# Reordering the end of a deformable-patch, attention and soft-MoE kernel: last turn, last weight chunk, final pairs and stores

**Trace summary.** One profiled execution on the slowest core, in us unless ns is written; L12 is line 12 of the kernel. 1 busy time (PEld: TensorE's weight loads), 2 busy tenths in 40 slices (PEclk: granted clock), 3 DMA queues, 4 the chain that ended last, 5 costly groups with the idle time before them and its releaser, 6 DMA issues.

```text
span 483.7 us, 9272 instructions
## 1 busy us (share of the span) xinstructions
PE 419.8 (87%) x3570; PEld 297.5 (62%) x3570; DVE 237.0 (49%) x485; ACT 159.0 (33%) x470; POOL 152.9 (32%) x320
## 2 busy tenths in 40 slices
PE   6998897998799599999999978899978768777895
PEld 3546564867486399999999964455534434334552
DVE  0187997799983638777776650112111111111353
ACT  1076102054012525766666672221211111102122
POOL 0047775777750326445454340000000000000042
PEclk9999998899999679999999985999998989989955
DMA  8972043720023699000020050799999999999134
GB/s 266 370 237 67 1 164 131 266 99 3 2 100 91 225 427 410 9 3 1 1 100 1 1 196 1 295 407 422 423 421 421 422 423 421 421 423 422 76 110 121
DMA packets 27231, 101.58 MB, mean 210 GB/s; under 512 B 4527, under 2 KB 15793, under 8 KB 18353
## 3 DMA queue, kind: packets, MB, share of 16 engines
q1 hardware_dynamic: 25457, 100.81, 53.6%
q0 software_dynamic: 1728, 0.16, 0.7%
HBM read 92.25 MB, written 8.70 MB: 209 GB/s over the span
## 4 chain that ended last, share of the span: by engine, by line
PE 61%; DVE 13%; DMA 13%; ACT 5%; SPq 3%; issue 3%; POOL 0%; POOLq 0%; DVEq 0%; ACTq 0%
DMA arena<-weights 13%; DVE arena L752 8%; PE psum L515 5%; PE psum L630 5%; PE psum L437 5%; PE psum L525 5%; PE psum L653 4%; PE psum L419 4%; PE psum L609 4%; PE psum L445 4%; PE psum L407 3%; SPq L386 3%; DVE psum L749 3%; PE psum L696 3%; PE psum L564 3%
## 5 line engine op out<-in xcount | busy, mean ns | idle before, releaser
L419 PE MATMUL psum<-arena 128*128 128x128 f32 x540 | 64.9, 281 | 13.5 <-DVE arena L752 9.9
L419 PEld LDWEIGHTS psum<-arena 128*128 128x128 f32 x540 | 62.1, 151 | 18.6 <-DVE arena L752 12.0
L752 DVE TENSOR_TENSOR arena<-arena,psum 128x2304 f32<-128x2304 f32 x27 | 68.9, 2553 | 7.5 <-PE psum L419 6.7
L1265 POOL TENSOR_TENSOR arena<-arena 113x192 f32<-113x192 f32 x16 | 9.4, 590 | 181.5 <-ACT arena L1066 181.5
L883 DVE COPY arena<-psum 128x192 f32<-128x192 f32 x16 | 5.7, 358 | 121.5 <-PE psum L653 121.5
L609 PE MATMUL psum<-arena 128*32 128x384 f32 (+1 forms) x384 | 37.9, 464 | 21.2 <-issue 19.5
L1054 ACT ACTIVATE arena<-psum 128x768 f32<-128x768 f32 x16 | 13.0, 811 | 122.3 <-PE psum L630 122.3
L630 PE MATMUL psum<-arena 128*32 128x384 f32 x512 | 52.7, 530 | 0.0
L653 PE MATMUL psum<-arena 128*32 128x192 f32 x768 | 35.6, 327 | 4.1 <-DMA arena<-weights 4.1
L630 PEld LDWEIGHTS psum<-arena 128*32 128x32 f32 x512 | 19.7, 117 | 26.3 <-issue 26.3
L653 PEld LDWEIGHTS psum<-arena 128*32 128x32 f32 x768 | 27.0, 110 | 10.9 <-issue 6.2
(11 more groups left out here) (156 smaller groups left out, 742.8 us busy)
## 6 DMA issues: line engine op xcount, KB each, us to landing
arena<-weights SPq DMA_DIRECT2D x64, 1152.0 KB, 24.9
far_d<-arena SPq DMA_DIRECT2D x3, 1152.0 KB, 8.6
arena<-far_d SPq DMA_DIRECT2D x3, 1152.0 KB, 5.4
arena<-x_halo SPq DMA_DIRECT2D x2, 1296.0 KB, 11.4
arena<-x_cols SPq DMA_DIRECT2D x2, 1152.0 KB, 7.7
off_d<-arena SPq DMA_DIRECT2D x3, 768.0 KB, 4.5
out<-arena SPq DMA_DIRECT2D x3, 672.0 KB, 4.2
arena<-txt SPq DMA_DIRECT2D x1, 1848.0 KB
```

What stands on the lines that cost most here:

```text
L419: last = nc.tensor.matmul(acc[:, 128 * n:128 * n + 128], piece(c, wt, slice(128 * half, 128 * half + 128)), ident, is_transpose=True, star ...
L752: nc.vector.tensor_tensor(pixels(prod_v[:, n % PRODS]), window(ck, i, j), bcast_c(tap_w), ALU.mult).then_inc(prod_v_done, 1)
```

**Starting point.**

- median of 3 executions: 486.94 us (485.88 to 489.27)
- the profiled execution, its own time: 485.76 us
- its span in the trace: 483.7 us
- PE busy: 419.8 us (87% of the span)
- DVE, ACT, POOL busy: 237.0, 159.0, 152.9 us
- mean granted TensorE clock: 0.927

**Task.**

```python
sl = _l2_normalize(slots) * scale[:, None]
logits = jnp.einsum('sd,btd->bst', sl, tok)
dispatch_w = jax.nn.softmax(logits, axis=-1)
combine_w = jax.nn.softmax(logits, axis=-2)
y = jnp.einsum('btd,bst->bsd', xn, dispatch_w)
y = jnp.einsum('sio,bsi->bso', fc1_weight, y) + fc1_bias
y = jax.nn.gelu(y, approximate=False)
y = jnp.einsum('sio,bsi->bso', fc2_weight, y) + fc2_bias
out = jnp.einsum('bsd,bst->btd', y, combine_w)
...
h = h + _L0_ffn_ref(_layernorm(h, axis=-1), ...)
```

**Patch.**

- PE: `turn(15)` stands ahead of `down(14)`; `g1T` has two buffers, and VectorE's copies are reordered to match.
- The last chunk of weights comes in two transfers, blocks 0 to 3 and 4 to 5, and the last half of `down(15)` waits for the second ahead of block 4.
- `keep_going` issues 3 and then 4 matmuls of 128 by 128, whose result nobody reads, after `down(15)` and after `turn_back(15)`.
- The final pairs use four banks for the gathers in place of two. Four gathers go first, then two combines and two gathers in turn. `pair_y` and the scaled part now lie in buffers that were `g1` and `g1T`.
- Even pairs are copied by VectorE, odd ones by ScalarE. The adds run three pairs behind. For the last pair VectorE adds both images.
- Nine stores of 1 or 2 pairs in place of five; the last token row of the first 14 pairs is stored after pair 14, and that of the last two pairs goes with their own stores.

```diff
--- before.py
+++ after.py
@@ -53,7 +53,9 @@
 SAMP_CUT = (0, 4, 8, 12, KC * HT)
 PIECES = len(SAMP_CUT) - 1
 CONSTS = 7
-STORE_CUT = (0, 4, 8, 12, 14, 16)
+STORE_CUT = (0, 2, 4, 6, 8, 10, 12, 14, 15, 16)
+DEEP, PAIRS = 2, 4
+LAST_CUT, EARLY = 4, 14
 HB = B // 2
 PE_TURN = {"back_to_tokens": -2.75, "normed_transpose": 1.00, "project_queries": 1.90, "project_values": 2.10, "scores": 2.75, "attend": 3.30,
            "mixture_transpose": 4.70, "logits": 5.05, "slots_transpose": 5.90, "weights_transpose": 6.65, "dispatch": 6.95}
@@ -198,9 +200,10 @@
         region(ffn_at, KEEP + SHARED)
         yT = carve(DC, 2, HB, 2, SLOTS)
         g1 = carve(128, 1, FF)
-        g1T = carve(128, 1, FT, 128)
+        g1T = carve(128, 2, FT, 128)
         y2 = carve(128, 2, D)
-        pair_y = carve(2 * SLOTS, 4, D)
+        pair_y = g1.rearrange("p a (r d) -> p (a r) d", d=D)
+        out_part = g1T[0:TOK, 0].rearrange("p j n -> p (j n)").rearrange("p (r d) -> p r d", d=D)
 
         psum = ctx.enter_context(nc.psum_tensor("psum", [128, 8 * 512], f32))
         bank = lambda n: psum[:, 512 * n:512 * n + 512]
@@ -230,9 +233,10 @@
         h1T_ps = psum[:, 2048:2048 + FT * 128]
         y2_ps = bank(6)[:, 0:D]
         yT_ps = bank(7)[0:DC, 0:256].rearrange("p (j n) -> p j n", j=2)
-        pair_ps = [bank(n)[:, 0:D] for n in (2, 3)]
-
-        fin_ps = [(bank(6)[0:TOK, 0:D], bank(0)[0:TOK, 0:D]), (bank(7)[0:TOK, 0:D], bank(1)[0:TOK, 0:D])]
+        pair_ps = [bank(n)[:, 0:D] for n in (2, 3, 4, 5)]
+
+        fin_ps = [[bank(n)[0:TOK, 0:D] for n in pair] for pair in ((6, 0), (7, 1))]
+        warm_ps = bank(0)[:, 0:128]
 
         def sem(name):
             return ctx.enter_context(nc.semaphore(name))
@@ -241,6 +245,7 @@
         ld_x, ld_first = [sem(f"ld_x{ck}") for ck in range(HT)], [sem(f"ld_first{k}") for k in range(KC)]
         ld_w, ld_qk, ld_cols, ld_const = sem("ld_w"), sem("ld_qk"), [sem("ld_cols2"), sem("ld_cols1")], sem("ld_const")
         ld_txt, ld_slots = sem("ld_txt"), sem("ld_slots")
+        ld_rest = sem("ld_rest")
         ld_ring, ld_bias = [sem(f"ld_ring{r}") for r in range(RING)], sem("ld_bias")
 
         off_done, off_taken, abs_done, off_checked = sem("off_done"), sem("off_taken"), sem("abs_done"), sem("off_checked")
@@ -267,7 +272,8 @@
 
         y_cleared = sem("y_cleared")
         fc1_done, gelu_done, h1T_done, h1T_taken, fc2_done, y2_done = (sem(n) for n in ("fc1_done", "gelu_done", "h1T_done", "h1T_taken", "fc2_done", "y2_done"))
-        yT_done, yT_taken, pair_done, pair_taken = sem("yT_done"), sem("yT_taken"), sem("pair_done"), sem("pair_taken")
+        yT_done, yT_taken, pair_done = sem("yT_done"), sem("yT_taken"), sem("pair_done")
+        pair_taken = [sem("pair_taken0"), sem("pair_taken1")]
         fin_done, out_done, stored = sem("fin_done"), sem("out_done"), sem("stored")
         rsum2_done, out_scaled, out_added = sem("rsum2_done"), sem("out_scaled"), sem("out_added")
 
@@ -383,7 +389,13 @@
                 if n >= RING:
                     kind, pair = user_of[n - RING]
                     sp.wait_ge(fc1_done if kind == "up" else fc2_done, pair // 2 + 1)
-                sp.dma_start(ring[r], weights[n]).then_inc(ld_ring[r], 16)
+                if n < CHUNKS - 1:
+                    sp.dma_start(ring[r], weights[n]).then_inc(ld_ring[r], 16)
+                    return
+
+                parts = weights[n].rearrange("p (i j d) -> p i j d", i=2, d=D)
+                sp.dma_start(down_w[r][:, :, 0:LAST_CUT], parts[:, :, 0:LAST_CUT]).then_inc(ld_ring[r], 16)
+                sp.dma_start(down_w[r][:, :, LAST_CUT:FT], parts[:, :, LAST_CUT:FT]).then_inc(ld_rest, 16)
 
             sp.wait_ge(patches, 1)
             sp.dma_start(bias1, fc1_b).then_inc(ld_bias, 16)
@@ -392,10 +404,11 @@
                 load_chunk(n)
             for lo, hi in zip(STORE_CUT[:-1], STORE_CUT[1:]):
                 sp.wait_ge(out_done, hi)
-                sp.wait_ge(out_added, hi)
-                sp.dma_start(out[2 * lo:2 * hi, 0:TOK - 1].rearrange("b t d -> t b d"), h[0:TOK - 1, 2 * lo:2 * hi, :]).then_inc(stored, 16)
-
-            sp.dma_start(out[:, TOK - 1:TOK].rearrange("b t d -> t b d"), h[TOK - 1:TOK]).then_inc(stored, 16)
+                sp.wait_ge(out_added, min(hi, HB - 1))
+                rows = TOK - 1 if hi <= EARLY else TOK
+                sp.dma_start(out[2 * lo:2 * hi, 0:rows].rearrange("b t d -> t b d"), h[0:rows, 2 * lo:2 * hi, :]).then_inc(stored, 16)
+                if hi == EARLY:
+                    sp.dma_start(out[0:2 * hi, TOK - 1:TOK].rearrange("b t d -> t b d"), h[TOK - 1:TOK, 0:2 * hi, :]).then_inc(stored, 16)
             sp.wait_ge(stored, 16 * len(STORE_CUT))
 
         @block.tensor
@@ -648,9 +661,11 @@
                     for a in sorted({i // 2 for i in slots}):
                         wait_chunk("down", 2 * q + a)
                     for j in range(FT):
+                        if MS * q + slots[-1] == SLOTS - 1 and j == LAST_CUT:
+                            pe.wait_ge(ld_rest, 16)
                         for i in slots:
                             w = down_w[chunk_of["down", 2 * q + i // 2] % RING]
-                            last = nc.tensor.matmul(y2_ps[32 * i:32 * i + 32, :], g1T[:, 0, j, 32 * i:32 * i + 32], w[:, i % 2, j, :],
+                            last = nc.tensor.matmul(y2_ps[32 * i:32 * i + 32, :], g1T[:, q % 2, j, 32 * i:32 * i + 32], w[:, i % 2, j, :],
                                                     start=False, stop=(j == FT - 1), tile_position=(0, 32 * i), skip_group_check=True)
                 last.then_inc(fc2_done, 1)
 
@@ -665,42 +680,53 @@
 
             pe.wait_ge(ld_bias, 32)
             pe.wait_ge(y_cleared, 1)
-            for q in range(MG + 1):
+            def keep_going(n):
+                for _ in range(n):
+                    nc.tensor.matmul(warm_ps, ident, ident, start=True, stop=True)
+
+            for q in range(MG):
                 if q:
                     turn(q - 1)
-                if q < MG:
-                    up(q)
+                up(q)
                 if q >= 2:
                     turn_back(q - 2)
+                if q == MG - 1:
+                    turn(q)
                 if q:
                     down(q - 1)
+            turn_back(MG - 2)
+            down(MG - 1)
+            keep_going(3)
             turn_back(MG - 1)
-
+            keep_going(4)
             pe.wait_ge(yT_taken, MG)
 
             def gather_pair(p):
 
-                if p >= 2:
-                    pe.wait_ge(pair_taken, p - 1)
+                if p >= PAIRS:
+                    pe.wait_ge(pair_taken[p % 2], (p - PAIRS) // 2 + 1)
                 for j in range(2):
-                    last = nc.tensor.transpose(pair_ps[p % 2][:, DC * j:DC * j + DC], yT[:, j, p].rearrange("p b s -> p (b s)"), ident[0:DC, 0:DC])
+                    last = nc.tensor.transpose(pair_ps[p % PAIRS][:, DC * j:DC * j + DC], yT[:, j, p].rearrange("p b s -> p (b s)"), ident[0:DC, 0:DC])
                 last.then_inc(pair_done, 1)
 
             def combine(p):
-                pe.wait_ge(pair_taken, p + 1)
-                if p >= 2:
-                    pe.wait_ge(out_done, p - 1)
-                    pe.wait_ge(out_scaled, p - 1)
+                pe.wait_ge(pair_taken[p % 2], p // 2 + 1)
+                if p >= DEEP:
+                    pe.wait_ge(out_done, p - DEEP + 1)
+                    pe.wait_ge(out_scaled, p - DEEP + 1)
                 for b in range(2):
                     rows = slice(SLOTS * b, SLOTS * b + SLOTS)
-                    last = nc.tensor.matmul(fin_ps[p % 2][b], combT[rows, p, :], pair_y[rows, p % 4, :], start=True, stop=True)
+                    last = nc.tensor.matmul(fin_ps[p % DEEP][b], combT[rows, p, :], pair_y[rows, p % 4, :], start=True, stop=True)
                 last.then_inc(fin_done, 1)
 
-            gather_pair(0)
-            for p in range(HB):
-                if p + 1 < HB:
-                    gather_pair(p + 1)
+            for p in range(PAIRS):
+                gather_pair(p)
+            for p in range(0, HB, 2):
                 combine(p)
+                combine(p + 1)
+                if p + PAIRS < HB:
+                    gather_pair(p + PAIRS)
+                    gather_pair(p + PAIRS + 1)
 
         @block.vector
         def _(ve):
@@ -866,29 +892,47 @@
             nc.vector.reciprocal(rsum2, sum2).then_inc(rsum2_done, 1)
             ve.wait_ge(rsum2_done, 1)
 
+            def add(p, b):
+                return nc.vector.scalar_tensor_tensor(h[:, 2 * p + b, :], fin_ps[p % DEEP][b], rsum2[:, 2 * p + b:2 * p + b + 1], h[:, 2 * p + b, :], ALU.mult, ALU.add)
+
             def add_first(p):
                 ve.wait_ge(fin_done, p + 1)
-                nc.vector.scalar_tensor_tensor(h[:, 2 * p, :], fin_ps[p % 2][0], rsum2[:, 2 * p:2 * p + 1], h[:, 2 * p, :], ALU.mult, ALU.add).then_inc(out_done, 1)
-
-            for q in range(MG):
+                last = add(p, 0)
```

(59 more changed lines are left out.)

**Estimate beforehand.** PE was taken as the limit of the last 40 us until only stores run. With the clock kept: 486.9 - 10 (pairs) - 1.3 (tail) - 0.1 (front) + 1 (store lag) = 476.5 us, range 473 to 486.

**Outcome.** Change in run time: +0.96%.

| | before | changed |
|---|---|---|
| median, 9 executions each | 487.01 us (485.88 to 489.27) | 492.51 us (490.08 to 493.76) |
| span of the profiled execution | 483.7 us | 488.7 us |
| PE busy | 419.8 us | 412.1 us |
| mean granted TensorE clock | 0.927 | 0.937 |

The ratio of the means is 1.0096, with a 95% interval of 1.0071 to 1.012: slower by about 1%, although PE is busy for less time at a higher mean clock. The forecast was 476.5 us.

A forecast was written before the change was run, and what follows sets the result against it.

The forecast's parts named there:

- The tail: After PE's end at 477.2 to the span's end, 6.5 us: one small store and no GpSimd last save 1.3.
- the 1 us of lag: At the end, 2.8 MB of stores need about 10 us at 270 GB/s and finish perhaps 1 us behind.
- The clock: In the final pairs, 2.4 GHz is kept in place of 1.2; falling anyway, given a third, yields 485.5 us.
- Its reason: Between the last down and the pairs, fillers and four gathers in a row fill part of the thin stretch 454 to 457.
- The pairs: Sixteen final pairs at about 0.75 us each take 12 us in place of 21 to 23: 10 us less.
- The part ahead of the pairs: Before the pairs, moving the last turn ahead gains 0.5 us of 1.8; fillers take about 0.4 back.
- The way to slower: In the final part, the clock falls as before and ten small stores plus fillers outweigh the tail's gain: about 488.5 us.

**Why the prediction was wrong.**

The forecast was 476.5 us and the measured time 492.51 us, up from 487.01. The main cause is the shape of the two last stores. Each writes 113 token rows where all stores of many rows before wrote 112, and for 16 us at the end the trace shows a DMA share of 0.07, as of one engine of 16, at 23 GB/s. With the two stores put back to 112 rows, and their last row sent in a small store of its own, the kernel took 479.23 us, 13.3 less. With one of the two at 113 rows it took 485.25. In the kernel before, with its last store of 336 KB grown to 339 KB by the 113th row and no store added, the time rose from 486.75 to 500.96 us.

The Trainium skill, "DMA: Bandwidth & Descriptors", section "Why a DMA increments its semaphore by 16 and not by 1", says that a DMA uses the largest number of engines up to 16 that divides the slowest dimension of both sides. By that rule 113, a prime, leaves one engine, and 112, which is 7 times 16, takes all sixteen. The traces agree: 0.07 and 23 GB/s for 113 rows, 0.74 and 210 GB/s in a stretch of 112-row stores. No run here tried any other number of rows near these two.

Step by step:

- **The tail, the step that failed.** The prediction let all 2.8 MB of stores flow at the 270 GB/s of the trace before, with 1 us for their lagging behind, and took 1.3 us off the tail of 6.5 for one small store in place of two and for no GpSimd at the last pair. The rate was read from stores of 112 rows, and the diff changed just that number for two of them. The tail from PE's end to the span's end became 19.4 us (469.3 to 488.7). With 112 rows it was 5.3 (472.2 to 477.5), and the 1 us of lag didn't come. The prediction also misread the tail before: 477.2 is where the last pair but one ended on PE, and the last ended at 477.8, so the tail was 5.9 and the saving is 0.7 in place of 1.3.
- **The clock, right in what happened.** The prediction gave two chances in three to 2.4 GHz being kept through the pairs. It was kept: the granted clock was 1.00 in place of 0.50, and the last add ended 8.8 us earlier.
- **Its reason, only half right.** Filler matmuls and four gathers in a row were to fill, together, the stretch in which PE has little to do. They aren't both needed. The kernel before with only the seven filler matmuls took 479.13 us, with the clock at 1.00. The changed kernel with 112-row stores and no fillers took 477.68, also at 1.00, and with the old place of the last turn besides 478.98, still at 1.00.
- **The pairs, a gain oversized.** The prediction halved PE's 1.43 us a pair to about 0.72, let waits make it 0.75, and had sixteen pairs take 12 us in place of 21 to 23, 10 less. They took 13.1 us (456.27 to 469.34) in place of 21.9 (455.93 to 477.78), 8.8 less, at 0.86 us a pair in the middle. PE itself was busy for 0.79 us of the 0.86 (half of 0.48 + 0.51 + 0.58). The new order of the pairs is no faster as such: at the same clock the old one took 0.83. So twice the granted clock made a pair of the old order 1.7 times as fast, and not twice.
- **The part ahead of the pairs, right.** The prediction gave 0.5 us to moving the last turn and its copy (0.82 and 0.97 us) off the end of the chain, and took 0.4 back for the fillers. From the start of the last `up` to the end of the last `down` the kernel before took 13.4 us and the changed one 12.9: 0.5 gained. In the other traces it was 12.9 with the new place of the turn, and 13.4 or 13.5 with the old one at full clock. The fillers made the way from there to the end of the first eight gather transposes 2.67 us in place of 2.42, a cost of 0.25. Taking them out gave 1.5 us between medians, but the ranges overlap, so more than the 0.25 isn't shown.
- **The way to slower, the wrong one.** It was the clock falling as before, with small stores and fillers on top, 488.5 us. The clock didn't fall, and the small stores of 112 rows cost nothing that shows.

With the two stores at 112 rows the time was still 2.7 us above the forecast. The pairs account for 1.2 of it and the tail for 0.6, and the 1 us of lag that didn't come works the other way. Some 2 us aren't located; the executions of that kernel spread over 4.3 us.

**What to carry to other kernels.**

When a diff changes the row count of a transfer, price it anew: a rate read from 112 rows says nothing of 113, and one or two such stores at the very end can cost more than the computing ahead of them gains. Here the odd last row was better sent by itself (24 KB landed 2.7 to 3.2 us after its issue) than joined to the rest. And when PE is fully busy at half its clock, look for the stretch in which it fell before rearranging the loop: seven matmuls in that stretch, without any new order, gave 8.3 us. To see what moving one step is worth, measure from a point ahead of it in the same trace: the end of the last `down` came only 0.1 us earlier counted from the start of the span, and 0.5 us earlier counted from the last `up`.

**What the runs showed of the hardware.**

- In the kernel before, a granted clock of 0.50 (1.2 GHz) did not rise in the 20 us (457.8 to 477.8) that PE was busy without a pause, in pairs of 64-row matmuls and 96-column transposes. The same pairs ran at 1.00 from start to end where seven filler matmuls stood ahead of them and the clock hadn't fallen first. The Trainium skill, "TensorE: Matmul & The Clock Gate", section "What's actually happening", says that activity releases the throttle. The trace before doesn't agree, if activity is taken as the profile's busy share: 4.00 of 4.00 us busy from 464 to 468, and 0.50.
- The same thin stretch went before a fall of the clock and before none. In the first 2.00 us after the last `down` PE was busy for 0.87 us in the kernel before and for 0.88 in the changed one with 112-row stores and no fillers. In the next 2.00 us it was 1.72 with gathers and combines by turns, one pair at a time, and the clock fell; it was 2.00 with eight transposes in a row, and the clock stayed. What decides between the two was not settled. The two windows of each, before first:

```profile
454.38:456.38 2.00, 0.87 (x6) 0.54 (x6) 0.39 (x2) 0.59 (x2) 0.00 (x0) 1.00 0.00 0
456.38:458.38 2.00, 1.72 (x12) 0.93 (x10) 1.27 (x4) 0.42 (x1) 0.42 (x1) 0.79 0.00 0
456.29:458.29 2.00, 0.88 (x7) 0.63 (x8) 0.39 (x2) 0.59 (x2) 0.00 (x0) 1.00 0.00 0
458.29:460.29 2.00, 2.00 (x22) 1.48 (x19) 1.43 (x5) 1.54 (x5) 0.49 (x1) 1.00 0.01 4
```

- Stores of 113 rows wrote their 768-byte pieces (192 numbers of an image's token) at 23 GB/s and a DMA share of 0.07; in the stretch where stores of 112 rows overlap the computing the mean was 207 to 210 GB/s.
